# GNN kernel on one core: seven picked columns in the first stage, and the picked group moved in the layer stages

**Profiler page.** How to read it: one execution, slowest core, us unless ns; L and a number is a source line. 1 busy time by engine, 2 the same in 40 slices (tenths; PEclk the granted TensorE clock), 3 DMA queues, 4 the chain that set the end, 5 groups by cost and what they waited for, 6 DMA issues and landing times.

```text
span 1870.2 us, 43308 instructions
## 1 busy us (share of the span) xinstructions
PE 1114.0 (60%) x13511; PEld 973.0 (52%) x13511; DVE 1376.1 (74%) x3957; ACT 907.5 (49%) x1654; POOL 1136.8 (61%) x1184
## 2 busy tenths in 40 slices
PE   3376556556555456557556558945664655664688
PEld 1365555556423346546546447634654654654576
DVE  7465544554446799999989937869999999997472
ACT  5332122132133566556556537435655656654563
POOL 1777777777650777777777541037777777774400
PEclk8588778788756778878878859977887887887699
DMA  4454444444411587887888741027778778777401
GB/s 125 110 138 115 116 116 118 116 117 115 110 40 50 186 321 293 297 301 294 296 298 297 287 140 45 13 70 255 287 290 310 288 287 312 287 291 270 124 24 36
DMA packets 157479, 354.54 MB, mean 190 GB/s; under 512 B 32380, under 2 KB 105981, under 8 KB 130799
## 3 DMA queue, kind: packets, MB, share of 16 engines
q1 hardware_dynamic: 113695, 265.93, 38.5%
q0 software_dynamic: 40128, 87.57, 18.1%
q10 hardware_dynamic: 3600, 0.40, 0.2%
HBM read 101.26 MB, written 252.53 MB: 189 GB/s over the span
## 4 chain that ended last, share of the span: by engine, by line
POOL 42%; issue 19%; PE 14%; DVE 9%; ACT 7%; DMA 7%; DVEq 1%; ACTq 1%; SPq 0%; POOLq 0%
POOL rows L525 41%; DMA rows<-table,src_i 4%; PE ps L905 3%; PE ps L974 2%; PE ps L963 2%; DVE state L1272 2%; PE ps L1003 2%; PE ps L883 1%; DVE state L1278 1%; PE ps L1013 1%; ACT turned L787 1%; DVE state L1286 1%; DVE match_v L1247 1%; DMA states<-state 1%; PE ps L930 1%
## 5 line engine op out<-in xcount | busy, mean ns | idle before, releaser
L525 POOL DMA_INDIRECT rows<-table,src_i x1092 | 1053.5, 965 | 521.3 <-issue 321.5
L905 PE MATMUL ps<-second,match_v 128*128 128x128 bf16 x8892 | 649.0, 234 | 82.0 <-DVE match_v L1247 80.7
L905 PEld LDWEIGHTS ps<-second,match_v 128*128 128x128 bf16 x8892 | 578.4, 106 | 132.0 <-DVE match_v L1247 117.9
L1272 DVE SCALAR_TENSOR_TENSOR state<-state,lim,ps 128x256 f32<-128x256 f32 x832 | 393.8, 473 | 52.3 <-ACT ps L716 47.3
L1278 DVE SCALAR_TENSOR_TENSOR state<-state,keep,ps 128x256 f32<-128x256 f32 x832 | 394.8, 475 | 0.0
L1247 DVE TENSOR_SCALAR match_v<-ps,node_f 128x512 bf16<-128x512 f16 x741 | 354.5, 478 | 16.4 <-PE ps L905 16.1
L902 PE MATMUL ps<-second,nothing 128*128 128x512 bf16 x39 | 23.7, 608 | 501.9 <-DVE match_v L1247 501.9
L902 PEld LDWEIGHTS ps<-second,nothing 128*128 128x128 bf16 x39 | 4.0, 104 | 515.3 <-DVE match_v L1247 515.3
L1286 DVE SCALAR_TENSOR_TENSOR state<-state,keep,rows 128x128 f32<-128x128 f32 x364 | 126.5, 348 | 183.3 <-DMA rows<-table,src_i 170.3
L641 ACT ACTIVATE turned<-spread,node_h 128x512 f32<-128x512 f16 x234 | 166.9, 713 | 174.6 <-PE ps L905 172.1
L714 ACT ACTIVATE ps<-rows 128x512 f32<-128x512 f32 x182 | 108.0, 594 | 220.1 <-DMA rows<-table,src_i 134.8
(11 more groups left out here) (242 smaller groups left out, 1105.3 us busy)
## 6 DMA issues: line engine op xcount, KB each, us to landing
states<-state SPq DMA_DIRECT2D x208, 1024.0 KB
states<-state SPq DMA_DIRECT2D x104, 256.0 KB
rows<-table,src_i POOLq DMA_INDIRECT x1092
spread<-picks SPq DMA_DIRECT2D x40, 128.0 KB, 5.3
table<-second SPq DMA_DIRECT2D x12, 256.0 KB, 2.3
table<-own SPq DMA_DIRECT2D x5, 320.0 KB, 3.5
out<-cur SPq DMA_DIRECT2D x6, 256.0 KB, 2.3
rows<-states,end_i POOLq DMA_INDIRECT x75, 3.6
```

Of the source, the lines that this page charges most:

```text
L525: pool.indirect_dma_start(rows[:, n % RING, j], None, table[q], bass.IndirectOffsetOnAxis(ap=src_i[:, k:k + 1], axis=0)).then_inc(gathered ...
L905: last = nc.tensor.matmul(pulled_to[:, j], chosen[:, j * P:(j + 1) * P], split[:, b, c], start=False, stop=False)
L1272: nc.vector.scalar_tensor_tensor(out=state[:, g, j, 0:2 * D].rearrange("p (a f) -> p a f", a=2), in0=state[:, pg, pj, 0:2 * D].rearrange(" ...
```

**Starting point.**

| what | value |
|---|---|
| median of 3 runs | 1868.01 us (1865.19 to 1869.57) |
| the profiled execution | 1871.99 us, span 1870.2 us |
| busy: TensorE | 1114.0 us (60%) |
| busy: VectorE | 1376.1 us (74%) |
| busy: ScalarE | 907.5 us (49%) |
| busy: GpSimd | 1136.8 us (61%) |
| GpSimd's gathers in the chain that ended last | 41% of the span |

**Reference program.**

```python
h = relu(layernorm(x))
out = h + segment_sum(norm * h[src], dst) + ...        # first stage: a sum
x = x + relu(out @ W.T + b)
...
for l in range(2):                                     # two layer stages
    h = layer_norm(x)
    m = concat([h[dst], h[src]]) @ W_pre + b_pre       # per tower
    mean, mean2 = segment_sum(m, dst) / deg, segment_sum(m * m, dst) / deg
    mn, mx = segment_min(m, dst), segment_max(m, dst)
    aggs = concat([mean, mn, mx, sqrt(relu(mean2 - mean * mean) + eps)])
    ...                                                # scale, W_post, W_lin, MLP, residuals
```

**Modification.** In the first stage GpSimd gathers columns 0 to 24 of a turn and TensorE picks columns 25 to 31, which lie in groups 6 and 7; the comparisons are 896 wide in place of 512, and VectorE's begin after step 0. In the layer stages the picked group is group 6 and no longer group 7; it has four columns as before. The three-part scratch `turned` holds one square tile of ScalarE in place of two.

```diff
-PICK = RING - 1
+TURN = RING * G
+PICK = RING - 2
+WIDE = 8
+FIRST_PICK = (25, PICK * G, PICK * G)
+PICKED = (TURN - 25, G, G)
+SPREAD_MAX = PICKED[0] * P
+HALVES = 3 * 4 * D // SPREAD_MAX
...
-AFTER_V = {4 + t: t for t in range(len(PICK_V))}
+AFTER_V = [{shift + t: t for t in range(len(PICK_V))} for shift in (0, G, G)]
...
-        spread = sb("spread", [P, G * P], F16)
-        match_v = sb("match_v", [P, SLOTS_V, G * P], BF16)
+        spread = sb("spread", [P, SPREAD_MAX], F16)
+        match_v = sb("match_v", [P, SLOTS_V, SPREAD_MAX], BF16)
...
+                if q == 1:
+                    sp.wait_ge(spread_in, 16 * (TURNS + 1))
+                if q < 2:
+                    sp.dma_start(spread[:, 0:PICKED[q] * P], turns_of[0:1].to_broadcast(
+                        [P, PICKED[q] * P])).then_inc(spread_in, 16)
...
                         sp.wait_ge(scanned, i * (RING * inc) + (scanned_before(q) + (s + 1) * inc))
...
-                        if s == PICK - 1:
+                        if s == RING - 2:
                             sp.wait_ge(matched_a, i * len(PICK_A) + (q * TURNS + 1) * len(PICK_A))
-                            sp.dma_start(spread[:], turns_of[bass.ds(i + 1, 1)].to_broadcast(
-                                [P, G * P])).then_inc(spread_in, 16)
+                            sp.dma_start(spread[:, 0:PICKED[q] * P],
+                                         turns_of[bass.ds(i + 1, 1)].to_broadcast(
+                                             [P, PICKED[q] * P])).then_inc(spread_in, 16)
...
-                    if n % RING == PICK:
+                    mine = [j for j in range(G) if not is_picked(q, n % RING * G + j)]
+                    if not mine:
                         continue
...
-                    for j in range(G):
+                    for j in mine:
...
+                if HALVES == 1 and u:
+                    act.wait_ge(matched_a, turn + u)
+                w = PICKED[q] * P
-                nc.scalar.activation(turned[:, u % 2], spread[:], ACT.Square,
+                nc.scalar.activation(apart[:, u % HALVES, 0:w], spread[:, 0:w], ACT.Square,
...
-                        for j in range(G):
+                        for j in range(PICKED[q]):
                             for c in range(3):
-                                last = nc.tensor.matmul(pulled_to[:, j], chosen[:, j * P:(j + 1) * P],
+                                last = nc.tensor.matmul(pulled_to[j // G][:, j % G], chosen[:, j * P:(j + 1) * P],
                                                         split[:, b, c], start=False, stop=False)
...
+                                p = s * G + j - FIRST_PICK[0]
+                                if p == 0 and j:
+                                    dve.wait_ge(pulled, i + 1)
                                 dve.wait_ge(scanned, done)
                                 nc.vector.scalar_tensor_tensor(
...
-                                    in1=pulled_to[:, j] if s == PICK else rows[:, s, j],
+                                    in1=pulled_to[p // G][:, p % G] if p >= 0 else rows[:, s, j],
```

More of the change, by code:

```diff
@@ L116, in graph_layers @@
         table = [nc.dram_tensor(f"table{q}", (NB * P, D), F32).ap() for q in range(PHASES)]
-        picks = nc.dram_tensor("picks", ((TURNS + 1) * G, P), F16).ap()
+        picks = nc.dram_tensor("picks", ((TURNS + 1) * WIDE, P), F16).ap()
         states = [nc.dram_tensor(f"states{q}", (P * K + 1, D if q == 0 else 4 * D), F32).ap()
@@ L200, in graph_layers @@
         second = sb("second", [P, 5 * BATCH * D * 2])
-        spread = sb("spread", [P, G * P], F16)
-        match_v = sb("match_v", [P, SLOTS_V, G * P], BF16)
-        match_a = sb("match_a", [P, SLOTS_A, G * P], BF16)
+        spread = sb("spread", [P, SPREAD_MAX], F16)
+        match_v = sb("match_v", [P, SLOTS_V, SPREAD_MAX], BF16)
+        match_a = sb("match_a", [P, SLOTS_A, SPREAD_MAX], BF16)
         nothing = sb("nothing", [P, P], BF16)
@@ L220, in graph_layers @@
         turned_h = acc
+        apart = turned[:].rearrange("p r f -> p (r f)")[:, 0:HALVES * SPREAD_MAX].rearrange(
+            "p (h f) -> p h f", h=HALVES)
         part = znorm
@@ L252, in graph_layers @@
         ps_c, ps_s = banks[6], banks[7]
-        pulled_to = ps_c.rearrange("p (j f) -> p j f", j=G)
-        spread_p = ps_s[:, 0:G * P // 2].bitcast(F16)
+        pulled_to = [b.rearrange("p (j f) -> p j f", j=G) for b in (ps_c, ps_o[0])]
+        spread_p = ps_s.bitcast(F16)
         lift = [ps[:, s * 3 * 512:(s + 1) * 3 * 512].rearrange("p (a j f) -> p a j f", a=3, j=G)
@@ L391, in nst_turn, with is_picked, gathers, gathered_before @@
             return 16 * (q * per_stage + n // RING + 1)
+        def is_picked(q, c):
+            return FIRST_PICK[q] <= c < FIRST_PICK[q] + PICKED[q]
+        def gathers(q, s):
+            return sum(not is_picked(q, s * G + j) for j in range(G))
+        def gathered_before(q, s):
+            return 16 * TURNS * sum(gathers(c, s) for c in range(q))
         def per_step(q):
@@ L468, in _ @@
                     sp.wait_ge(picks_a, 1)
-                    sp.dma_start(picks[0:TURNS * G], scaled[0:TURNS * G, 0].bitcast(F16)[:, 0:P]
+                    sp.dma_start(picks[0:TURNS * WIDE], scaled[0:TURNS * WIDE, 0].bitcast(F16)[:, 0:P]
                                  ).then_inc(picks_st, 16)
-                    sp.dma_start(picks[TURNS * G:], scaled[0:G, 0].bitcast(F16)[:, 0:P]
+                    sp.dma_start(picks[TURNS * WIDE:], scaled[0:WIDE, 0].bitcast(F16)[:, 0:P]
                                  ).then_inc(picks_st, 16)
                     sp.wait_ge(picks_st, 32)
-                    turns_of = picks.rearrange("(i j) p -> i (j p)", j=G)
-                    sp.dma_start(spread[:], turns_of[0:1].to_broadcast([P, G * P])
-                                 ).then_inc(spread_in, 16)
+                turns_of = picks.rearrange("(i j) p -> i (j p)", j=WIDE)[
+                    :, (FIRST_PICK[q] % WIDE) * P:(FIRST_PICK[q] % WIDE + PICKED[q]) * P]
+                if q == 1:
[3 more added lines that the diff above has]
+                        [P, PICKED[q] * P])).then_inc(spread_in, 16)
                 view = states[q][0:P * K].rearrange("(p k) f -> p k f", k=K)
@@ L608, in _ @@
             act.wait_ge(picks_t, 1)
-            nc.scalar.copy(scaled[0:TURNS * G, 0].bitcast(F16)[:, 0:P], ps_o[0][0:TURNS * G, 0:P]
+            nc.scalar.copy(scaled[0:TURNS * WIDE, 0].bitcast(F16)[:, 0:P], ps_o[0][0:TURNS * WIDE, 0:P]
                            ).then_inc(picks_a, 1)
@@ L632, in spread_turn @@
                 act.wait_ge(matched_v, i * len(PICK_V) + (q * TURNS * len(PICK_V) + 1))
-                act.wait_ge(spread_in, i * 16 + 16 * (q * TURNS + 1))
-                nc.scalar.copy(ps_s[:, 0:G * P // 2], spread[:].bitcast(F32)).then_inc(spread_a, 1)
+                act.wait_ge(spread_in, i * 16 + 16 * (q * TURNS + min(q, 1) + 1))
+                nc.scalar.copy(ps_s[:, 0:PICKED[q] * P // 2],
+                               spread[:, 0:PICKED[q] * P].bitcast(F32)).then_inc(spread_a, 1)
             def match(q, i, u):
@@ L639, in match @@
                 turn = i * len(PICK_A) + q * TURNS * len(PICK_A)
-                act.wait_ge(used_a, turn + (u + SLOTS_A - 1))
-                nc.scalar.activation(turned[:, u % 2], spread[:], ACT.Square,
+                if HALVES == 1 and u == 0:
+                    act.wait_ge(used_a, turn + SLOTS_A)
+                else:
+                    act.wait_ge(used_a, turn + (u + SLOTS_A - 1))
+                if HALVES == 1 and u:
+                    act.wait_ge(matched_a, turn + u)
+                w = PICKED[q] * P
+                nc.scalar.activation(apart[:, u % HALVES, 0:w], spread[:, 0:w], ACT.Square,
                                      bias=node_h[:, b:b + 1]).then_inc(square_a, 1)
                 act.wait_ge(square_a, turn + (u + 1))
-                nc.scalar.activation(match_a[:, u % SLOTS_A], turned[:, u % 2], ACT.Relu,
+                nc.scalar.activation(match_a[:, u % SLOTS_A, 0:w], apart[:, u % HALVES, 0:w], ACT.Relu,
                                      bias=ones[:, 0:1], scale=-1.0).then_inc(matched_a, 1)
@@ L707, in _ @@
                             act.wait_ge(pulled, i + (TURNS * (l + 1) + 1))
-                            source = pulled_to
+                            source = pulled_to[0]
                         else:
-                            act.wait_ge(gathered[g], i * (16 * G) + 16 * G * (TURNS * (l + 1) + 1))
+                            act.wait_ge(gathered[g], i * (16 * G) + (
+                                gathered_before(l + 1, g) + 16 * G))
                             source = rows[:, g]
@@ L834, in _ @@
             pe.wait_ge(picks_v, 1)
-            nc.tensor.transpose(ps_o[0][0:TURNS * G, 0:P], merged[:, 0, 0:TURNS * G], ident[:]
+            nc.tensor.transpose(ps_o[0][0:TURNS * WIDE, 0:P], merged[:, 0, 0:TURNS * WIDE], ident[:]
                                 ).then_inc(picks_t, 1)
```

(38 more changed lines are left out.)

**Predicted.** The prediction took TensorE's picking plus the closed loop's gap to bound the first stage, 32.1 + 8.1 = 40.2 us a turn; 1868 us before, plus 85 there and 8 in the layer stages, gave 1961 us, range 1940 to 1982.

**Effect.** The kernel now needs 5.3% more time.

| kernel | median | ratio to before, 95% interval |
|---|---|---|
| before | 1867.05 us (1865.19 to 1869.57, 4 runs) | |
| after | 1965.74 us (1963.8 to 1966.74, 4 runs) | 1.0526 (1.0508 to 1.0545) |

The change makes the kernel 98.7 us slower. In the profiled executions the span grows by 91.8 us, from 1870.2 to 1962.0 us (the one of before took 1871.99 us, 4.9 us over its median). The issue times of the stores and table loads place it: the first stage's last store of states comes at 590.51 us and no longer at 512.05 us (+78.5 us); from the load of the table to the last store, the first layer stage takes 482.6 and no longer 472.3 us (+10.3), the second 483.2 and no longer 476.0 us (+7.2). The rest gets 4.2 us shorter.

The account below looks back on a forecast made before the run.

Parts of the forecast that it names:

- GpSimd paced the first stage and would need 31.3 us: First stage: GpSimd's gathers set the pace, a picking every 35.1 us; with three fewer, GpSimd alone needs 31.3 us a turn.
- 525 products take 32.1 us: First stage, TensorE: 525 picking products take 30.8 us a turn, about 32.1 us with the opening and closing products.
- A closed loop adds 8.1 us to each turn: First stage: the next broadcast waits for group 6's picked columns, so a gap of about 8.1 us follows each turn's picking.
- The 85 us of the sum for this stage: First stage: turns of 40.2 us, last picking starting at 562 us, not 483, and a 6 us longer tail lose 85 us.
- The layer stages' stall is mostly hidden, 8 us: Layer stages: group 6's lift waits for picking, stalling 2 us a turn; VectorE's 2.08 us spare hides most, 8 us for both.
- The strongest way to not slower, a hidden round trip (1842 us): First stage: broadcast's round trip hides behind picking, turns last 33 us, gaining about 26 us; chance of faster 0.03, same 0.01.

**Why the prediction was right, and where it was off.**

The prediction was 1961 us (1940 to 1982), with slower at 0.96; measured were 1965.74 us. The main cause of the 98.7 us is that in the first stage a turn became TensorE's picking plus the whole way back from its end to the next turn's start, 32.5 + 7.4 = 39.9 us, where GpSimd's gathers had set 35.1 us and the first two turns 26 us. The first stage's part alone cost 79 us, the layer stages' part alone 22 us.

**GpSimd paced the first stage and would need 31.3 us.** The first half was right: gathers were 56.7% of the chain before. After, GpSimd waited 113.3 us for VectorE in that stage and no longer 6.1 us, so its saved gathers bought nothing.

**525 products take 32.1 us.** Right: 32.5 us. Both rates of the sum stood in the trace of the kernel before. The first products of a turn, after 7.6 us without any, run at 1.2 GHz and the rest at 2.4 GHz, as the view by windows of the changed kernel shows (columns: stretch, length, then busy time and instructions of TensorE, its weight loads, VectorE, ScalarE and GpSimd, TensorE's granted clock, DMA share, GB/s):

```profile
117.00:120.00 3.00, 3.00 (x29) 2.91 (x28) 1.70 (x5) 2.73 (x3) 1.14 (x2) 0.50 0.20 59
122.00:148.00 26.00, 26.00 (x469) 26.00 (x467) 15.47 (x35) 8.34 (x8) 14.71 (x16) 1.00 0.28 80
```

The Trainium skill, TensorE: Matmul & The Clock Gate, What you observe, gives gaps of about 107 ns and then about 56 ns for 128-column products issued back to back; the trace agrees, with 3 us / 29 = 103 ns and 26 us / 469 = 55 ns. With a third of the products left out the kernel took 1848.6 us, 117 us less than the changed kernel, with turns of 30.6 us.

**A closed loop adds 8.1 us to each turn.** Right in mechanism, 7.4 us in size: the broadcast was priced at over 4 us and took 3.7. With the broadcast moved into a second tile, early in the turn, the gap fell to 5.0 us and the kernel took 1940.8 us, 25 us less than the changed kernel. The Trainium skill, Trainium Kernel Development and Optimization, Best Practices, advises double buffering so that DMA overlaps compute; this run agrees. But it gave back a quarter of the whole loss only, as the picking itself is over GpSimd's 31.3 us and the other 5.0 us stay, in which VectorE makes eight scan steps and the first comparison. The 85 us of the sum for this stage were 79 us: 12 turns at 0.3 us less make 4 of the 6, and the first picking starts at 77.06 and not at 80 us.

**The layer stages' stall is mostly hidden, 8 us.** This term was too small: they cost 22 us between medians, 18 of them placed in the two stages by the traces. The 2 us a turn were right: in the first layer stage, with the layer stages' part alone, VectorE stands 2.24 us in front of the picked group in each of the 13 turns, 29 us. That most of it is hidden was right too, but the hidden share was put too high. The slack was read from one wait of 2.08 us. VectorE's waits for a lift over the whole stage show it better (us in total, times, longest): the kernel before, the layer stages' part alone, and the same with the lift freed from the picking.

```profile
DVE state L1272 <- ACT ps L716: 20.9, 18, 2.5
```

```profile
DVE state L1313 <- ACT ps L749: 32.0, 18, 2.2
```

```profile
DVE state L1314 <- ACT ps L750: 22.1, 17, 2.1
```

The stall took the place of waits that were there already, and what it adds to them, 11.1 us, is about what the stage grew by, 10.2 us; in the second layer stage they grew from 26.4 to 32.7 us, and the stage by 7.7 us. The waits of before are missing in the early turns: the longest is 0.6 us in the second and third, and 1.4 to 2.5 us in eight of the ten later ones. VectorE starts a layer stage behind GpSimd: in the first it makes its first scan step at 626.8 us, where the first gather starts at 603.9 us. Before, it made that up in quick early turns. The broadcasts' issue times mark the turns; first the kernel before, then the one with the layer stages' part alone:

```profile
657.04 0.35 SPq L488 DMA_DIRECT2D spread<-picks  x1
...
690.46 0.36 SPq L488 DMA_DIRECT2D spread<-picks  x1
...
724.18 0.35 SPq L488 DMA_DIRECT2D spread<-picks  x1
...
1073.50 0.35 SPq L488 DMA_DIRECT2D spread<-picks  x1
```

```profile
660.00 0.35 SPq L511 DMA_DIRECT2D spread<-picks  x1
...
695.06 0.36 SPq L511 DMA_DIRECT2D spread<-picks  x1
...
730.96 0.35 SPq L511 DMA_DIRECT2D spread<-picks  x1
...
1084.22 0.35 SPq L511 DMA_DIRECT2D spread<-picks  x1
```

Before, the second and third turn took 33.4 and 33.7 us, until the gathers, 28 in about 35.1 us, held VectorE; now none is under 35.06 us, so the lag is never made up. GpSimd is no later: its last gather starts at 1063.1 us in the one and 1063.6 us in the other. Where ScalarE lifted old rows for the picked group and didn't wait for the picking there, the kernel took 1867.8 us, as before. So the stall is the cause, and the order of the gathers isn't. The turns of 35.4 to 36.0 us have one more wait for a lift, of 0.2 to 0.8 us; why those lifts come late was not isolated.

**The strongest way to not slower, a hidden round trip (1842 us),** did not come about: the broadcast waited for picked columns in each turn. That the total came within 5 us of the forecast is in part luck: the 6 us too many in the first stage and the 14 us too few in the layer stages cancelled in part.

With only five columns picked in the first stage and group 7 in the layers, the kernel took 1849.7 us, 20 us faster than before: some 31 us of picking and gap fit under GpSimd's 27 gathers, which take 33.8 us. So moving gathers to TensorE was not wrong in itself; seven columns are past the point where the two engines' turns meet.

**What to carry to other kernels.**

When work moves from the engine that paces a loop to one that looks idle, add up the receiver's whole turn: its work, and the way from its last result back to its next input. If a store or transfer of the loop comes to depend on that result, the two add instead of overlapping. And read slack as the sum of the engine's waits over the whole stage, not from one wait: an engine that starts behind has none until it has caught up, here 20.9 us in 13 turns and not 13 x 2.08 us.

**What the runs showed of the hardware.**

The broadcast's time did not go by its size here. Of the changed kernel, by DMA issues (size, median from issue to landing), the 128 KB broadcasts of the layer stages and the 224 KB ones of the first stage:

```profile
spread<-picks SPq DMA_DIRECT2D x27, 128.0 KB, 5.1
spread<-picks SPq DMA_DIRECT2D x14, 224.0 KB, 3.8
```

The DMA engines are 76% busy in the layer stages and 35% in the first stage. The larger transfer lands 1.3 us sooner. With a third of the products left out the engines are 47% busy in the first stage, and the same 224 KB take 4.1 us. That the load makes the difference fits these rows; no run changed the load alone. The Trainium skill, SBUF — State Buffer, The DMA setup-cost knee, fits a transfer as 2 us + bytes / 436e3; the estimate by it is 2.5 us for 224 KB, and the measured 3.8 us stands in its place.

VectorE's comparison grew from 0.48 to 0.68 us for 512 to 896 columns, ScalarE's square from 0.72 to 1.04 us: 75% more columns cost 42 and 44% more time.
